# Residual block of wavelets, convolutions and window attention: the residual is built in a buffer of its own, and x is added to it there by accumulating transfers

## The diff under test

The residual (everything that is added to x) gets a place of its own in `x_all`, and two places are left for images. VectorE writes it there from the bands in eight operations (`cross_bands`, `cross_left`, `cross_low`, `merge`), two of whose results lie in the free buffers of the exponentials. GpSimd then issues 16 transfers an image that read x from DRAM and add it into the residual (`add_input`, `accum_op=ALU.add`), in two halves around the low halves of chunk 2; SyncE stores the sum after the next image's fills. The load of the image after the next is issued during this image's convolutions; its statistics and the first half of its wavelets are taken in this image's attention. ScalarE normalises a chunk of the next image earlier and masks the queries before `filt_1`. The last image is merged in place as before, but its low part and its stores go in halves, over two queues. In the set-up the load of image 1 goes ahead of the fills, and the first image's wavelets go ahead of the weights; the two parts of the split weights lie in other buffers for it. The lists of tiles and banks follow the new order.

```diff
-NX = 3
+NX = 2
...
-        x_all = sb("x_all", [P, NX, XQ])
+        x_all = sb("x_all", [P, NX + 1, XQ])
...
-        gate = sb("gate", [P, QPIX])
-        v_in = sb("v_in", [P, QPIX])
+        work = sb("work", [P, 4, QPIX])
+        gate, v_in, att, projected = (work[:, j, :] for j in range(4))
...
+            def add_input(img, parts):
+
+                pool.wait_ge(merged, img.i + 1)
+                for q in parts:
+                    for at, of in pieces(q):
+                        pool.dma_start(residual[C * q:C * q + C, at:at + RUN],
+                                       x_rows[bass.ds(C * img.i, C), of:of + RUN], accum_op=ALU.add
+                                       ).then_inc(added, 16)
...
             def step_image(img, nxt, prev):
                 if nxt is not None:
-                    low_parts(nxt)
+                    low_parts(nxt, range(0, 2))
+                if prev is not None:
+                    add_input(prev, range(0, 2))
+                if nxt is not None:
+                    low_parts(nxt, range(2, 3))
+                if prev is not None:
+                    add_input(prev, range(2, NQ))
+                if nxt is not None:
+                    low_parts(nxt, range(3, CH))
                     fill_low(nxt, img)
...
+            for q in range(NQ):
+                load(IMAGES[1], q)
             sp.wait_ge(dve_cleared, 3)
             sp.wait_ge(normed, CH)
             for half in range(2):
...
             def step_image(img, nxt, prev):
-                if prev is not None:
-                    store_spread(prev, img)
                 after = IMAGES[img.i + 2] if img.i + 2 < B else None
                 if after is not None:
-                    need(sp, stored[after.place], 16 * X_DMAS * after.trip)
-                    for q in range(NQ):
-                        if q > 0:
-                            sp.wait_ge(scored, UNITS * img.i + (0, 1, 2, 4)[q])
+                    sp.wait_ge(stats, img.i + 1)
+                    sp.wait_ge(split, CH * (img.i + 1))
+                    for q, mark in enumerate(("ss_1", "hh_0", "h1_1", "hh_1")):
+                        wait_tile(sp, img, mark)
                         load(after, q)
                 if nxt is not None:
                     next_fills(nxt, img)
-
-            for q in range(NQ):
-                load(IMAGES[1], q)
+                if prev is not None:
+                    sp.wait_ge(added, 16 * X_DMAS * (prev.i + 1))
+                    for q in range(NQ):
+                        store(prev, q)
+
             sp.wait_ge(bias_ready, 1)
             sp.dma_start(bias_parts[N:P, :], bias_low[:, :]).then_inc(bias_low_loaded, 16)
             over_images(step_image)
-            store_spread(LAST, None)
-            for p in range(NX):
-                sp.wait_ge(stored[p], 16 * X_DMAS * ((B - 1 - p) // NX + 1))
+            for half in range(2):
+                store_last(sp, half, 0)
...
             norm_chunk(FIRST, 0)
             norm_chunk(FIRST, 1)
+            norm_chunk(FIRST, 2)
+            norm_chunk(FIRST, 3)
             act.wait_ge(set_up, W_STEPS + 2)
             for g in range(2):
                 for d in range(2):
-                    last = nc.scalar.activation(w_part[:, 0, :, g, d, :], w_high[:, g], ACT.Copy)
+                    last = nc.scalar.activation(w_part[0][:, :, g, d, :], w_high[:, g], ACT.Copy)
             last.then_inc(w_parted, 1)
-            norm_chunk(FIRST, 2)
-            norm_chunk(FIRST, 3)
...
                 log_norms(img)
+                if nxt is not None and prev is not None:
+                    log_variance(nxt, img)
+                    invert_deviation(nxt)
+                invert_norms(img)
+                need(act, gated, 2 * img.i)
+                value(0)
+                if nxt is not None and prev is not None:
+                    norm_ready(nxt)
+                    norm_low_low(nxt, 0)
                 if prev is not None:
                     need(act, merged, img.i - 1)
                     project(img, 0)
                     project(img, 1)
-                need(act, gated, 2 * img.i)
-                value(0)
                 hidden(0)
                 hidden(1)
-                if nxt is not None:
+                if prev is None:
                     log_variance(nxt, img)
                     invert_deviation(nxt)
-                invert_norms(img)
+                    norm_ready(nxt)
+                    norm_low_low(nxt, 0)
+                if nxt is not None:
+                    norm_bands(nxt, 0)
+                    scale_bands(nxt, 0)
                 value(1)
                 filt(0)
                 if nxt is not None:
-                    norm_ready(nxt)
-                    norm_chunk(nxt, 0)
+                    norm_chunk(nxt, 1)
                 hidden(2)
                 hidden(3)
-                if nxt is not None:
-                    norm_chunk(nxt, 1)
+                mask_queries(img)
                 filt(1)
-                need(act, merge_step, 4 * img.i)
+                need(act, merged, img.i)
                 high(0, 0)
                 high(1, 0)
-                mask_queries(img)
                 if nxt is not None:
-                    norm_low_low(nxt, 2)
+                    norm_chunk(nxt, 2)
                 exp_unit(img, 0)
                 if nxt is not None:
-                    norm_bands(nxt, 2)
-                    scale_bands(nxt, 2)
+                    norm_low_low(nxt, 3)
                 exp_unit(img, 1)
                 place_values(img, 1)
                 exp_unit(img, 2)
                 if nxt is not None:
-                    norm_low_low(nxt, 3)
+                    norm_bands(nxt, 3)
                 exp_unit(img, 3)
                 if nxt is not None:
-                    norm_bands(nxt, 3)
-                exp_unit(img, 4)
-                if nxt is not None:
                     scale_bands(nxt, 3)
-                for u in range(5, UNITS):
+                for u in range(4, UNITS):
                     exp_unit(img, u)
                 if nxt is not None:
                     square(nxt)
...
             dwt(FIRST, range(0, 1))
+            channel_affine(FIRST)
+            dwt(FIRST, range(1, CH))
...
-            dwt(FIRST, range(1, 2))
...
+
+            left, sum_at = (probs[:, j].rearrange("p w h n -> p (w h n)") for j in range(2))
+
+            def cross_bands(img):
+
+                for name in ("lh_0", "hl_0", "lh_1", "hl_1"):
+                    wait_evicted(dve, img, name)
+                nc.vector.tensor_tensor(highs[:, 0, :], highs[:, 0, :], highs[:, 2, :], ALU.add
+                                        ).then_inc(merge_step, 1)
+
+            def cross_left(img):
+
+                dve.wait_ge(weighted, UNITS * (img.i + 1))
+                dve.wait_ge(merge_step, 4 * img.i + 1)
+                nc.vector.scalar_tensor_tensor(out=left, in0=highs[:, 2, :], scalar=-2.0, in1=highs[:, 0, :],
+                                               op0=ALU.mult, op1=ALU.add).then_inc(merge_step, 1)
+
+            def cross_low(img, holder):
 
                 wait_evicted(dve, holder, "proj_0")
                 wait_evicted(dve, holder, "proj_1")
+                nc.vector.tensor_tensor(sum_at, projected, highs[:, 1, :], ALU.add).then_inc(merge_step, 1)
+                dve.wait_ge(merge_step, 4 * img.i + 3)
+                nc.vector.tensor_tensor(projected, projected, highs[:, 1, :], ALU.subtract
+                                        ).then_inc(merge_step, 1)
+
+            def merge(img):
+
+                need(dve, stored, 16 * X_DMAS * img.i)
                 dve.wait_ge(merge_step, 4 * img.i + 4)
+                for a, (mid, side) in enumerate(((sum_at, highs[:, 0, :]), (projected, left))):
+                    for e, op in ((0, ALU.add), (1, ALU.subtract)):
+                        last = nc.vector.tensor_tensor(residual_view[:, :, a, :, e], px(mid), px(side), op)
+                last.then_inc(merged, 1)
...
+            def merge_last_low(half):
+
+                wait_evicted(dve, EPILOGUE, f"proj_{half}")
+                dve.wait_ge(last_step, 4)
+                rows = slice(HR * half, HR * half + HR)
+                low = px(projected)[:, rows].unsqueeze(3).broadcast_to([P, HR, HW, 2])
                 for a in range(2):
+                    dst = last_view[:, rows, a, :, :]
                     last = nc.vector.tensor_tensor(dst, dst, low, ALU.add)
+                last.then_inc(merged_last, 1)
...
             def step_image(img, nxt, prev):
+                if nxt is not None and prev is not None:
+                    channel_mean(nxt, img)
                 floor_norms(img, 0)
                 floor_norms(img, 1)
-                if nxt is not None:
+                if prev is None:
                     channel_stats(nxt)
-                if nxt is not None:
+                    make_queries(img)
                     dwt(nxt, range(0, 1))
```

(147 more changed lines are left out.)

41 lines of the change are left out of this document (15 added, 26 removed).

## What the kernel has to compute

```python
def _gn(v, G=32, eps=1e-05):              # one group per channel
    ...
def layer(x, temperature, table, w_high1, w_high2, w_highout, w_qkv, w_dwconv, w_proj):
    ll, lh, hl, hh = _dwt_haar(x)          # four bands, 64 x 64
    filt = relu(_conv(concat([lh, hl], 1), w_high1, groups=2, pad=1))
    filt = relu(_conv(filt, w_high2))
    qkv = _conv(_conv(ll, w_qkv), w_dwconv, groups=3 * C, pad=1)
    v_inp = qkv[:, 2 * C:]
    v = v_inp * filt + v_inp
    xs = roll(ll, (-4, -4), (2, 3))        # windows of 8 x 8, 4 heads
    qn = q / max(norm(q), 1e-12)           # q: windows of xs
    attn = softmax((qn^T qn + bias) * temperature)
    out = conv(roll(window_reverse(v attn), (4, 4)), w_proj)
    yh = relu(_conv(concat([lh, hl, hh], 1), w_highout, groups=3, pad=1))
    return _idwt_haar(out, yh[:, :C], yh[:, C:2 * C], yh[:, 2 * C:])

return x + layer(_gn(x), ...)
```

## Baseline

| | |
|---|---|
| time, median of 3 (lowest to highest) | 551.79 us (549.04 to 556.09) |
| the profiled execution: its own time, its span | 550.96 us, 549.2 us |
| mean granted TensorE clock | 0.957 of full speed |
| busy: PE, DVE, ACT, POOL | 451.2 (82%), 435.3 (79%), 325.4 (59%), 147.7 us (27%) |
| chain that ended last | PE 45%, SyncE's queue 18%, ACT 15%, DVE 9%, DMA 6% |
| of it by line | convolutions L1075 33%, issue of fills L346 15%, wait for fills 4%, loads L452 2% |
| moved | 52.89 MB, mean 96 GB/s |
| the bands' low halves on POOL, L371, 32 chunks of an image's quarter | 28.0 + 81.4 us |
| the merge on DVE: L924, L931, L944 | 35.9, 38.9, 35.9 us |

### Its profile

One profiled execution on the slowest core, in us unless ns is written; L12 is line 12 of the kernel. 1 busy time (PEld: TensorE's weight loads), 2 busy tenths in 40 slices (PEclk: granted clock), 3 DMA queues, 4 the chain that ended last, 5 costly groups with the idle time before them and its releaser, 6 DMA issues.

```text
span 549.2 us, 26192 instructions
## 1 busy us (share of the span) xinstructions
PE 451.2 (82%) x12018; PEld 253.7 (46%) x12018; DVE 435.3 (79%) x564; ACT 325.4 (59%) x494; POOL 147.7 (27%) x214
## 2 busy tenths in 40 slices
PE   0106749998999799989998999899997999899950
PEld 0105225553655355545654555445653565355520
DVE  3899175898889969896989798979899798634871
ACT  0473218953897269845994489438972698345520
POOL 7276003340245005410524052402440054100000
PEclk9999979998999899989999999989998999999975
DMA  7004910270177207740586047802872072307006
GB/s 170 6 0 104 214 37 5 79 194 8 40 190 181 67 5 170 181 121 4 134 190 151 4 99 186 189 3 52 202 171 53 5 156 66 97 4 156 4 1 153
DMA packets 25789, 52.89 MB, mean 96 GB/s; under 512 B 8432, under 2 KB 11856, under 8 KB 25680
## 3 DMA queue, kind: packets, MB, share of 16 engines
q1 hardware_dynamic: 23552, 46.71, 36.3%
q0 software_dynamic: 1792, 4.33, 3.2%
q10 hardware_dynamic: 336, 0.19, 0.1%
HBM read 17.08 MB, written 16.78 MB: 62 GB/s over the span
## 4 chain that ended last, share of the span: by engine, by line
PE 45%; SPq 18%; ACT 15%; DVE 9%; DMA 6%; issue 4%; DVEq 0%; ACTq 0%
PE scores L1075 25%; SPq L346 15%; PE bank L1075 8%; ACT quer L649 5%; DMA stack<-staged 4%; ACT probs L630 3%; PE scores L1103 3%; PE group L1165 3%; PE group L1136 3%; DMA x_all<-in_x 2%; SPq L452 2%; ACT values L641 1%; ACT highs L624 1%; DVE inv_sum L974 1%; SPq L446 1%
## 5 line engine op out<-in xcount | busy, mean ns | idle before, releaser
L1075 PE MATMUL scores<-stack,w_conv 64*32 64x512 f16 x4608 | 147.2, 409 | 20.3 <-DMA stack<-staged 20.1
L1075 PEld LDWEIGHTS scores<-stack,w_conv 64*32 64x32 f16 x4608 | 70.8, 98 | 101.5 <-issue 51.2
L371 POOL TENSOR_TENSOR staged<-low_low,staged 128x256 f16<-128x256 f32 x32 | 28.0, 875 | 316.6 <-ACT sums L554 316.6
L630 ACT ACTIVATE probs<-scores,t_unit 128x1024 f32<-128x1024 f32 x64 | 71.1, 1110 | 36.3 <-PE scores L1103 35.9
L371 POOL TENSOR_TENSOR staged<-sums,staged 128x256 f16<-128x256 f32 x96 | 81.4, 873 | 0.0
L1103 PE MATMUL scores<-quer,q_unit 32*64 32x256 f32 x1024 | 69.9, 387 | 1.8 <-ACT quer L649 1.8
L1075 PE MATMUL bank<-stack,w_conv 64*32 64x512 f16 (+1 forms) x2736 | 68.8, 346 | 0.7 <-issue 0.7
L974 DVE RECIPROCAL inv_sum<-group 128x256 f32<-128x256 f32 x32 | 56.1, 1754 | 15.4 <-PE group L1124 15.4
L1075 PEld LDWEIGHTS bank<-stack,w_conv 64*32 64x32 f16 x2736 | 58.4, 92 | 13.7 <-issue 9.2
L748 DVE BATCH_NORM_STATS2 bn<-x_all 128x6 f32<-128x512 f32 x64 | 39.0, 679 | 20.6 <-DMA x_all<-in_x 20.6
L1103 PEld LDWEIGHTS scores<-quer,q_unit 32*64 32x64 f32 x1024 | 32.6, 131 | 37.5 <-issue 23.8
(11 more groups left out here) (127 smaller groups left out, 635.5 us busy)
## 6 DMA issues: line engine op xcount, KB each, us to landing
x_all<-in_x SPq DMA_DIRECT2D x128, 128.0 KB, 3.5
out<-x_all SPq DMA_DIRECT2D x128, 128.0 KB, 2.7
stack<-staged SPq DMA_DIRECT2D x72, 132.0 KB
stack<-staged POOLq DMA_DIRECT2D x24, 132.0 KB
stack<-staged SPq DMA_DIRECT2D x24, 99.0 KB
stack<-staged SPq DMA_DIRECT2D x24, 33.0 KB
stack<-staged POOLq DMA_DIRECT2D x8, 99.0 KB
stack<-staged POOLq DMA_DIRECT2D x8, 33.0 KB
```

Source lines behind the costliest of these rows:

```text
L371: last = pool.tensor_tensor(low[:, band], whole, high[:, band], ALU.subtract)
L630: nc.scalar.activation(probs[:, u % 2], scores[u % 2][:, :, :, :], ACT.Exp, scale=t_unit[:, :]).then_inc(exped, 1)
L1075: last = nc.tensor.matmul(bank[BANK_OF[name]][C * t:C * t + C, at:at + HW * rows], w_conv[2 * C * half:2 * C * half + 2 * C, split, pair, ...
```

## A guess before measuring

TensorE, nearly always busy, sets the pace, waiting only for the next image's fills, image 1's statistics and the end's stores. Minus 7.5, 12 and about 5.5 us make minus 25: 527 us, 8 times in 10 between 514 and 554.

## On the chip

The edit saved 5.4% of the run time.

The changed kernel takes 521.59 us (median of 4, 520.53 to 524.37) against 550.64 us (median of 4, 549.04 to 556.09): 0.946 of the time, 95% interval 0.939 to 0.954, or 29 us less. Its profiled execution took 521.49 us and has a span of 519.4 us. Ratios and their intervals in this document leave out the few executions that were longer at a lower granted clock; medians do not. From the page of the profiled execution: busy times, the chain by engine and by line, and the groups that answer to the table of before.

A forecast was written before the change was run, and what follows sets the result against it.

The forecast's parts named there:

- all three places that it named: Image 1's statistics in the set-up, minus 7.5 us; the seven changes of image, minus 12 us; the end, about 5.5 us.
- The last fill comes 1.7 us earlier at each of seven changes of image, 12 us.: Change of image: loads out of SyncE's queue, stores behind the fills, bands normalised earlier; 1.7 us an image, minus 12 us.
- the fills land about when the attention ends: Change of image: the next image's fills would land about at the attention's end, instead of 2.39 us after the last issue.
- Image 1's load ahead of the fills, 7.5 us.: Set-up: TensorE idles 7.58 us for image 1's mean, until 68.3 us; loads first and mean one convolution later save 7.5 us.
- The rest of the set-up is the same work in another order, counted as zero: Set-up, apart from image 1's loads and mean: the same work reordered, counted as zero.
- The end in halves and on two queues, 5.5 us.: End: the merge's low part and the stores, until 549.2 us; in halves and on two queues, about 5.5 us saved.
- 16 more issues on GpSimd make the last fill 6 us late, 568 us.: Each image: adding transfers at three times 0.56 us delay the last fill some 6 us, about 568 us; slower over 2%: 0.13.
- VectorE isn't last, nothing counted for its 6 us an image.: Merge in each image: VectorE loses some 6 us of work, but isn't last at the change of image, so nothing counted.

## Afterwards

### Why the prediction was right, and where its steps were not

The forecast was 25 us less, and 29 us less was measured; all three places that it named gave something. In two of the three the step that led to the number was not the one that the runs show, so that the total came out so near is in part luck.

**The main cause.** The largest single effect found is in the change of image: ScalarE normalises the next image's last chunk one exp earlier (and masks the queries and finishes the chunk before sooner), which releases the fills of the convolutions' input, *and* SyncE's queue in front of the fills is empty by then: in the changed kernel the loads end at 356.2 us, 21 us ahead of the fills at 377.3 us. With ScalarE's old order put back alone, the changed kernel took 544.7 us, 23 us more than 521.6. With the new order alone in the kernel before, it took 555.9 us against 551.0: in the image read there the bands were ready 40.3 us into it, but the loads of the image after the next held the queue until 43.6 us. The first of these loads waited 1.9 us for the stores of their buffer to land, the last four 2.4 us for the fourth unit's scores, which the kernel before makes them wait for. The residual's own buffer takes the stores and the loads out of the way here; whether another place for these loads would have done, without it, wasn't run.

**The price of the residual.** With the 16 adding transfers an image left out the kernel took 505.1 us. So x added by transfers costs 16.5 us; the six inner images go from 337.95 to 322.92 us. Together this is why 23 us of effect shows as only 10.4 us in the six inner images (348.38 us before).

**"The last fill comes 1.7 us earlier at each of seven changes of image, 12 us."** The size held: six of them gave 10.4 us. The reason held in part. The prediction had the chain run through the loads in front of the fills at each change of image, as the one that it read shows it, where the loads ended at 227.7 us and ScalarE's bands at 227.6 us. At the other six the bands came last, by 0.4 to 0.9 us where there were loads. It did name the earlier bands beside the emptied queue, but not that neither wait could move the fills without the other. And its "the fills land about when the attention ends" missed: TensorE still stood for them for 9.8 us ahead of images 2 to 7 together, where it was 14.8 us. That is 0.8 us an image; the rest of the gain is TensorE's clock, two paragraphs on.

**"Image 1's load ahead of the fills, 7.5 us."** This step missed. The stand of 7.6 us is gone, but not by the load's place alone: with the load put back behind the fills the kernel took 524.0 us, 2.4 us more. The time of 68.3 us that the step rests on was misread, too: it is the end of the first loads of image 2, and those of image 1 were issued by 65.7 us. "The rest of the set-up is the same work in another order, counted as zero" was the wrong half: the first image's wavelets ahead of the weights ended the first fills' issue at 41.6 us and not at 57.2 us. With that order undone and the load left in front it took 523.3 us. Either one brings the statistics nearly in time. The stretch up to the second image got 12.7 us shorter and not 7.5: beside the stand of 7.6 us came 3.4 us of clock and 1.8 us less of waiting for the second image's fills.

**The half clock was left out of the sum.** In the kernel before TensorE's granted clock fell after the stand for image 1's mean (to 0.59 over 4 us) and after six of the seven stands for the fills (to 0.71 over 5.8 us each). In the changed kernel it fell after two of seven. The prediction counted the stands alone. In the first image's window the clock rose from 0.95 to 1.00 and the busy time of nearly the same matmuls fell from 55.43 to 51.98 us: 3.4 us on top of the stand. In the six inner images TensorE's busy time fell by 6.2 us together (328.5 to 322.3 us), more than half of their 10.4 us. The Trainium skill (TensorE: Matmul & The Clock Gate, "What's actually happening") has two states, 1.2 and 2.4 GHz, and activity that releases the lower one; the windows here agree, with 0.50 granted in one stretch (244 to 246 us before) and 1.00 in another (248 to 250 us).

**"The end in halves and on two queues, 5.5 us."** It gave 6.5 us from the last projection to the end (19.9 to 13.45 us). With the stores whole and in one queue this part took 17.9 us, so by the traces 4.5 us are the stores' and 2.0 us what is left for the projection and merge in halves. By the medians putting the stores back cost 1.2 us only, so the share of the stores stays open between the two.

**"16 more issues on GpSimd make the last fill 6 us late, 568 us."** This rival didn't come about in that form. The issues kept GpSimd busy for 104.1 us / 112 = 0.93 us each, not three times 0.56 us, and the last chunk's low halves were done at 383.2 us, 5 us ahead of the eleventh fill (388.5 us), the first that needs them. The transfers did cost time, but in the fills: with them left out SyncE's 15 issues took 12.0 us an image and not 15.0 us, while in the image read in each they began as far into it (39.1 us against 39.3 us). That the shared DMA engines are what slows them is the likely reading; nothing else in these transfers was tried apart.

**"VectorE isn't last, nothing counted for its 6 us an image."** Its busy time fell by 44 us. No run isolates this. Without the adds TensorE was busy for 53.2 of 53.9 us an image, so at that pace VectorE's work doesn't end last in the changed kernel. In the kernel before this stays open.

### What to carry to other kernels

Where the chain of waits names one releaser, look at what else the same step waits for and when that came. Two waits that end within a few tenths of a microsecond must both be moved: here the earlier bands were worth nothing while the loads stood in front of the fills (555.9 us against 551.0) and 23 us once they were gone (521.6 against 544.7). Then look at what the second wait is itself held by: here four loads were held by a wait that the kernel itself puts in front of them. A stand of TensorE can cost more than its length: take the half clock after it from the windows. And an extra pass over memory that no compute engine waits for isn't free while transfers that do count are under way: here 16.5 us of 521.6.

### What the runs showed of the hardware

GpSimd's elementwise instruction, 128x256 with two inputs, took 0.65 us at its shortest, and 4.79 us beside VectorE's merge. The changed kernel's timelines of GpSimd and of VectorE:

```profile
358.05 4.79 POOL L388 TENSOR_TENSOR staged<-low_low,staged 128x256 f16<-128x256 f32 x1 [1.89 <-ACT sums L580]
...
357.30 2.51 DVE L974 TENSOR_TENSOR x_all<-probs,highs 128x1024 f32<-128x1024 f32 x2
359.63 2.74 DVE L974 TENSOR_TENSOR x_all<-work,probs 128x1024 f32<-128x1024 f32 x2
```

It ends at 362.8 us, just behind the four instructions of the merge at 362.4 us: the overlap says that it was held over several of them, not one (spans on GpSimd are rough). On the page its mean went from 875 to 1761 ns. The Trainium skill (SBUF — State Buffer, "SBUF: two separate sides") has VectorE instructions with two SBUF inputs and GpSimd exclude each other for a whole instruction; this agrees with the trace as far as the exclusion goes.

The granted clock doesn't follow from the length of a stand alone. In the kernel before it fell after the six stands for the fills of 2.03 to 3.27 us and stayed at 1.00 after the one of 1.85 us. Windows around one change of image there (columns as above):

```profile
240.00:242.40 2.40, 0.37 (x9) 0.06 (x8) 2.37 (x5) 0.00 (x0) 0.00 (x0) 1.00 0.45 105
242.40:244.00 1.60, 1.60 (x48) 0.92 (x56) 1.60 (x4) 1.50 (x2) 0.00 (x0) 0.72 0.04 10
244.00:246.00 2.00, 2.00 (x54) 0.96 (x42) 2.00 (x5) 0.84 (x1) 0.00 (x0) 0.50 0.00 0
```

In the changed kernel it fell after the stands of 2.01 and 2.04 us and stayed at 1.00 after the other five, of 0.57 to 1.87 us. The matmuls after the one of 2.01 us, and the window from there:

```profile
226.33 3.26 PE L1163 MATMUL scores<-stack,w_conv 64*32 64x512 f16 x64 [2.01 <-DMA stack<-staged]
...
226.33:232.10 5.77, 5.77 (x146) 2.69 (x146) 1.81 (x3) 4.08 (x6) 0.00 (x0) 0.70 0.97 224
```

The same in the changed kernel with ScalarE's old order put back, after a stand of 2.04 us:

```profile
114.68 1.96 PE L1167 MATMUL scores<-stack,w_conv 64*32 64x512 f16 x64 [2.04 <-DMA stack<-staged]
...
114.68:120.50 5.82, 5.82 (x158) 2.61 (x162) 2.56 (x5) 4.59 (x6) 0.00 (x0) 1.00 0.21 58
```

So stands of 2.01 and 2.04 us were followed by a fall in one kernel, and one of 2.04 us by none in another. What else decides it isn't settled by these runs.
